# Moving the output copies, the row transposes and the root in a routed expert kernel

### Which function is being tuned?

```python
x = x + xattn(layernorm(x), ctx, ctx)
# expert layer on fx = layernorm(x), 4096 rows of 128
scores  = einsum('btd,nd->btn', fx, router_w) + router_bias          # 16 experts
topv, topi = top_k(scores, 2); weights = softmax(topv)
mag     = einsum('td,ndh->tnh', fx, bank_mag)                        # h = 256
freq    = einsum('td,ndh->tnh', fx, bank_freq)
hidden  = tanh(mag) * cos(softplus(freq) + 0.1 + bank_phase)
out_all = einsum('tnh,nhd->tnd', hidden, bank_down)
out     = sum over the two chosen experts of weight * out_all
out     = out * rsqrt(mean(out * out, -1) + 1e-6) * norm_w
x = x + out
```

### What was edited?

Expert stage: ACT copies both halves of the outputs (`take_outputs`) at the end of its list, behind both logarithms, where the first half stood ahead of `take_x(T + 1, 0)`. PE transposes the first half of the next group's rows (`turn_x(T + 1, ..., 0)`) ahead of both down projections, where it stood between them. Tail: the rows of `expert_outputs` are numbered position by position instead of batch by batch, in the table of row numbers and in the view that is loaded; the inverse root goes from POOL (`pow`) to ACT (`Ln`, then `Exp` with scale -0.5), with a table load of ACT ahead of the tail; DVE computes the variance of group g-1 ahead of the mix of group g.

```diff
 def output_rows():
-    return np.ascontiguousarray((k * TOK + b * P + s).reshape(P, B * K).astype(np.int32))
+    return np.ascontiguousarray((k * TOK + s * B + b).reshape(P, B * K).astype(np.int32))
...
-    yg_v = yg.rearrange("(k b s) f -> s k b f", k=K, b=B)
+    yg_v = yg.rearrange("(k s b) f -> s k b f", k=K, b=B)
...
@@ PE, tiles
+                if t_in(T, 0, NTG - 1):
+                    turn_x(T + 1, 1 - par, 0)
                 if last:
                     old = table(pe, te_i, T - 1, E - 1)
                     down(T - 1, 0, old)
-                if t_in(T, 0, NTG - 1):
-                    turn_x(T + 1, 1 - par, 0)
-                if last:
                     down(T - 1, 1, old)
@@ ACT, tiles
-                if last:
-                    take_outputs(T - 1, 0)
                 if t_in(T, 0, NTG - 1):
                     take_x(T + 1, 0)
                 if first:
                     act.preload_act_table_set("natural_log")
                     for h in range(2):
                         logarithm(T, par, h)
                 if last:
+                    take_outputs(T - 1, 0)
                     take_outputs(T - 1, 1)
...
+            act.preload_act_table_set("natural_log_exp_and_others")
+
@@ ACT, results
+                if t_in(g, 1, NG + 1):
+                    wait_apart(act, (s["rms_var"], g))
+                    act.activation(batch(rs3, g - 1, GRP), batch(sse, g - 1, GRP), ACT.Ln).then_inc(s["rms_log"], 1)
+                    wait_apart(act, (s["rms_log"], g))
+                    act.activation(batch(rs3, g - 1, GRP), batch(rs3, g - 1, GRP), ACT.Exp, scale=-0.5).then_inc(s["rms_done"], 1)
                 if t_in(g, 0, NG):
                     ...
@@ DVE, results
+                if t_in(g, 1, NG + 1):
+                    (sse of group g - 1, moved from below)
                 if t_in(g, 0, NG):
                     (mix of the two outputs, as before)
-                if t_in(g, 1, NG + 1):
-                    (sse of group g - 1)
@@ POOL, results
-                if t_in(g, 1, NG + 1):
-                    root(s["rms_var"], s["rms_done"], batch(rs3, g - 1, GRP), batch(sse, g - 1, GRP), g - 1)
```

More of the change, by code:

```diff
@@ L226, in build @@
             theta_sum turns_done theta_done hid_done down_done o_copied
-            y_done sq_done rms_var rms_done yn_done out_ready out_done""".split()
+            y_done sq_done rms_var rms_log rms_done yn_done out_ready out_done""".split()
         s = {n: sem(n) for n in names}
@@ L1055, in results @@
             def results(g, par):
+                if t_in(g, 1, NG + 1):
+                    dve.wait_ge(s["sq_done"], GRP * g)
+                    dve.scalar_tensor_tensor(out=batch(sse, g - 1, GRP), in0=batch(ss, g - 1, GRP), scalar=1.0 / P,
+                                             in1=batch(eps_of, g - 1, GRP), op0=ALU.mult, op1=ALU.add).then_inc(s["rms_var"], 1)
                 if t_in(g, 0, NG):
@@ L1061, in results @@
                                                  in1=batch(o1, n), op0=ALU.mult, op1=ALU.add).then_inc(s["y_done"], 1)
-                if t_in(g, 1, NG + 1):
-                    dve.wait_ge(s["sq_done"], GRP * g)
-                    dve.scalar_tensor_tensor(out=batch(sse, g - 1, GRP), in0=batch(ss, g - 1, GRP), scalar=1.0 / P,
-                                             in1=batch(eps_of, g - 1, GRP), op0=ALU.mult, op1=ALU.add).then_inc(s["rms_var"], 1)
                 if t_in(g, 2, NG + 2):
@@ L1079, in _ @@
             pool.wait_ge(s["consts_in"], 16)
-            def root(var_sem, rstd_sem, out_, in_, count):
-                pool.wait_ge(var_sem, count + 1)
-                pool.tensor_tensor(out_, in_, halfneg[:, 0:GRP], ALU.pow).then_inc(rstd_sem, 1)
             def roots(G):
```

### Where does the old version spend its time?

The page is one execution under the profiler, slowest core; times in us unless marked ns, Lnnn a source line. Parts: engine busy times, 40 slices in busy tenths (PEclk is TensorE's granted clock), DMA queues, the critical chain, the costliest instruction groups (busy, mean ns, idle before and its releaser), DMA issues.

```text
span 432.1 us, 12442 instructions
## 1 busy us (share of the span) xinstructions
PE 258.0 (60%) x4062; PEld 232.5 (54%) x4063; DVE 300.6 (70%) x774; ACT 219.4 (51%) x427; POOL 239.2 (55%) x233
## 2 busy tenths in 40 slices
PE   0487886775987686330177878878898877410000
PEld 0376775664776575320076878877797776410000
DVE  5667879787989887329215897788779868602892
ACT  1342553434335353164038889789888978302420
POOL 2333335758486675757300177668666775670792
PEclk9997967698587969555559999999999999565555
DMA  7225454536364931116376736756676570106732
GB/s 244 83 76 174 109 172 126 171 112 182 85 183 116 323 79 62 39 38 140 76 232 220 224 110 240 257 160 201 231 245 182 175 257 30 35 7 192 224 96 73
DMA packets 69722, 64.62 MB, mean 150 GB/s; under 512 B 7785, under 2 KB 53136, under 8 KB 69680
## 3 DMA queue, kind: packets, MB, share of 16 engines
q1 hardware_dynamic: 63920, 55.00, 42.2%
q0 software_dynamic: 4608, 8.54, 6.0%
q10 hardware_dynamic: 1152, 0.54, 0.6%
HBM read 31.30 MB, written 12.81 MB: 102 GB/s over the span
## 4 chain that ended last, share of the span: by engine, by line
issue 24%; DVE 21%; PE 16%; POOL 12%; DMA 9%; SPq 9%; ACT 6%; DVEq 1%; POOLq 1%; ACTq 0%
PE ps L456 5%; POOL routed_rows L1110 5%; SPq L392 4%; PE ps L566 4%; DVE ca L1007 3%; DMA routed_rows<-rowb,slots 3%; POOL expert_outputs L1139 2%; DMA ca<-expert_outputs 2%; DVE hb L1024 2%; DVE turned L805 2%; DMA xt<-routed_rows 2%; SPq L397 1%; DVE turn L1013 1%; DVE ca L987 1%; PE ps L445 1%
## 5 line engine op out<-in xcount | busy, mean ns | idle before, releaser
L1139 POOL DMA_INDIRECT expert_outputs<-ob,oid x80 | 95.6, 1195 | 71.3 <-ACT ob L700 49.9
L557 PE MATMUL ps<-xtT,wst 128*128 128x128 f32 x640 | 80.3, 283 | 15.6 <-DVE ca L987 8.2
L557 PEld LDWEIGHTS ps<-xtT,wst 128*128 128x128 f32 x640 | 76.2, 196 | 18.6 <-issue 12.3
L1110 POOL DMA_INDIRECT routed_rows<-rowb,slots x56 | 55.4, 989 | 44.5 <-issue 34.3
L600 ACT COPY turned<-ps 32x128 f32<-32x128 f32 x128 | 32.8, 256 | 69.2 <-PE ps L437 67.6
L456 PE MATMUL ps<-turned 128*128 128x128 f32 x256 | 51.7, 366 | 12.9 <-issue 10.3
L456 PEld LDWEIGHTS ps<-turned 128*128 128x128 f32 x256 | 44.9, 265 | 16.0 <-issue 12.0
L566 PE MATMUL ps<-wdn,hb 128*128 x320 | 42.8, 291 | 14.5 <-DVE hb L1024 14.5
L566 PEld LDWEIGHTS ps<-wdn,hb 128*128 128x128 f32 x320 | 39.6, 202 | 16.9 <-issue 16.5
L987 DVE SCALAR_TENSOR_TENSOR ca<-ps,phT 128x512 f32<-128x512 f32 x40 | 27.3, 684 | 19.0 <-PE ps L557 17.2
L1090 POOL TENSOR_TENSOR rstd<-ve,halfneg 128x8 f32<-128x8 f32 x10 | 16.7, 1666 | 24.3 <-DVE ve L779 24.3
(11 more groups left out here) (126 smaller groups left out, 590.3 us busy)
## 6 DMA issues: line engine op xcount, KB each, us to landing
wst<-wmf SPq DMA_DIRECT2D x80, 256.0 KB
turned<-in_v_blocks SPq DMA_DIRECT2D x32, 256.0 KB, 2.8
xt<-routed_rows SPq DMA_DIRECT2D x80, 66.0 KB
xa<-in_x SPq DMA_DIRECT2D x8, 256.0 KB
masked<-in_ctx SPq DMA_DIRECT2D x16, 128.0 KB, 3.1
cs<-in_ctx SPq DMA_DIRECT2D x32, 64.0 KB, 2.5
masked<-expert_outputs SPq DMA_DIRECT2D x8, 256.0 KB, 3.5
ca<-expert_outputs SPq DMA_DIRECT2D x8, 256.0 KB, 4.2
```

The lines of the kernel that those rows point to most:

```text
L557: mm = pe.matmul(ps[:, 2 * q + k, (2 * i + c) * P:(2 * i + c + 1) * P], wst[p][:, w:w + P], xtT[h][:, (2 * q + i) * P:(2 * q + i + 1) * P] ...
L1110: pool.indirect_dma_start(xg, bass.IndirectOffsetOnAxis(ap=slots[is_last(R)][:, c:c + 1], axis=0), rowbs[is_last(R)][:, c * ROW:(c + 1) * ...
L1139: pool.indirect_dma_start(yg, bass.IndirectOffsetOnAxis(ap=oid[par][:, t:t + 1], axis=0), ob[:, t * P:(t + 1) * P], None, bounds_check=K * ...
```

### How long did it take before?

| what | value |
|---|---|
| median of three runs | 433.49 us (430.32 to 434.35) |
| profiled execution | 433.95 us, span 432.1 us |
| mean granted clock of TensorE, share of full speed | 0.804 |
| PE, DVE, ACT, POOL busy, share of the span | 60%, 70%, 51%, 55% |
| output scatters (L1139), POOL, x80 | 95.6 us busy, 1195 ns each; POOL idle before them 71.3 us, 49.9 us of it until ACT's `ob` copy (L700) |
| reload of mixed outputs (L412), 16 transfers of 256 KB | median 3.5 and 4.2 us to landing |

### Did it help?

Change in run time: +6.6%.

| | before | after |
|---|---|---|
| median | 430.65 us (10 runs, 428.21 to 434.76) | 461.17 us (10 runs, 456.60 to 465.98) |
| ratio after to before | | 1.0661, 95% interval 1.0607 to 1.0716 |
| profiled execution, its span | 433.95 us, 432.1 us | 460.75 us, 458.9 us |
| of the span: up to the first row-number copy (`oid`) | 217.8 us | 212.0 us |
| from there to the first reload of outputs (expert stage) | 172.1 us | 208.1 us |

The kernel is slower by 30.5 us by the medians. Some executions, four of the changed kernel among them (464.1 us and more), ran in a slower state of the chip, and the ratio compares only the others: by it the kernel is slower by 28.5 us. By stages, the expert stage grew by 36.0 us and the tail shrank by 3.4 us.

A forecast was written before the change was run, and what follows sets the result against it. The prediction took a loop from output copy through row-number copy, row loads, transposes and logarithms to bound the expert stage, 19.4 us a period against 14.7. Sum: 433.5 + 33 + 3 - 7 = 462 us, between 447 and 474.

The forecast's parts named there:

- this loop: Expert stage: output copy, row-number copy, row loads, transposes, logarithms, output copy; 7.2 + 7.6 + 4.6 = 19.4 us a period against 14.7.
- the loop closes seven times: Expert stage, groups 1 to 8: each period 4.7 us longer, 33 us in all.
- TensorE's clock: Expert stage: PE stalls some 5 us ahead of the transposes; its lowered clock may add half a microsecond a period, 3 us.
- the 1.44 us that ScalarE used to wait ahead of the output copy: Expert stage: the new ACT order saves this wait, 13 us over nine groups if nothing else bound.
- the gain of the tail: Tail: DVE's own steps, about 2.4 us a group, set the pace instead of 3.1 us; 7 us less with a shorter last chain.
- The total of 462 us: Whole kernel: 433.5 + 33 + 3 - 7 = 462 us; slower by over 1% given 0.90.
- The way in which it would have been faster: Expert stage: row loads well before transposes, loop never binds; 13 us and 7 us saved, 414 us; faster by over 1% 0.07.

### Why was the prediction right, and where a step was mis-sized?

The main cause of the slowdown is a dependence that closes on itself within one period of the expert stage. A group's first output copy on ScalarE releases GpSimd's four scatters and then its copy of row numbers; that releases the loads of the rows of a later group; their transposes on TensorE release ScalarE's row copy; and with the output copies moved behind the row copy, the table load and the logarithms, the next output copy waits for all of it. The period of the stage went from 14.7 to 19.8 us, which over seven periods is 35.5 us; TensorE waited 34.1 us in seven waits for rows where it had waited 1.9 us, and the stage grew by 36.0 us. With the row-number copy moved ahead of the four scatters in the changed kernel, and nothing else, the wait fell to 0.8 us and the kernel from 461.2 to 437.8 us. With the output copies alone moved in the kernel before, the loop closed as well and the kernel took 470.5 us; with the transposes alone moved, it closed through the down projection, and the kernel took 464.9 us (one execution each).

Point by point:

- The prediction held that this loop would close, from rows of the kernel before: 7.2 us from output copy to row-number copy, 7.6 us from there to the transposes, 4.6 us through the logarithms, 19.4 us. In the trace after, the three links are 7.1, 7.5 and 5.2 us in the mean of seven periods, 19.8 us together. This step was right, and it made the outcome.
- It held that the loop closes seven times and costs 33 us, and TensorE's clock 3 us more: 36 us against a measured 36.0 us. The count and the sum were right. The split was a little off: the first two links came out 0.1 us shorter each, and the third longer than the clock was allowed for.
- It counted at nothing the 1.44 us that ScalarE used to wait ahead of the output copy, as the loop binds. Right: in the changed kernel ScalarE waits 29.3 us for transposes ahead of its row copies, where it had waited 1.5 us.
- It held that TensorE's clock falls while TensorE idles, and adds about half a microsecond a period. It falls, and the price was, if anything, a little higher. After the last product ended at 308.87, TensorE idled until 315.66, and the windows of that time show it (window, length, busy time and count of PE, PEld, DVE, ACT and POOL, granted clock, DMA share, GB/s):

```profile
309.00:311.00 2.00, 0.00 (x0) 0.00 (x0) 2.00 (x3) 1.82 (x2) 1.77 (x1) 1.00 0.04 7
311.00:313.00 2.00, 0.00 (x0) 0.00 (x0) 2.00 (x4) 0.00 (x0) 1.89 (x1) 0.72 0.63 153
313.00:315.00 2.00, 0.00 (x0) 0.00 (x0) 0.66 (x1) 0.00 (x0) 1.39 (x3) 0.50 0.76 166
...
319.00:321.00 2.00, 2.00 (x11) 2.00 (x11) 1.10 (x1) 1.72 (x3) 0.00 (x0) 0.50 1.02 376
321.00:323.00 2.00, 2.00 (x15) 2.00 (x15) 0.82 (x2) 0.58 (x1) 0.55 (x1) 0.72 0.45 163
```

  The clock goes from 2.4 to 1.2 GHz in the window from 311 to 313, with TensorE idle, and back in that from 321 to 323, when it has been nearly always busy since 315.66. By that the transposes took 1.12 instead of 0.67 us and the first down projection 3.79 instead of some 2.05 us. The projection ended just after the logarithms (at 320.9 and 320.7), so that the loop lost about 0.8 us in such a period: it had 4.5 us from transposes to output copy in the period in which the transposes still ran at full clock (295.91 to 300.41), and 5.3 us in this one. In the six periods with a lowered clock this link took 4.9 to 5.4 us, together 4.5 us more than six times 4.5 us, where 3 us were forecast; not all of that need be the clock, as up to 0.9 us passed between the transposes and the down projection in which TensorE waited for nothing that the profile shows. The slow clock follows from the stall and adds to it; it does not explain it. The Trainium skill, "TensorE: Matmul & The Clock Gate", Part 1, says that half clock is the state of rest and that activity lifts it; these windows agree (0.50 with TensorE idle, 1.00 again from 323 on).
- The step that missed is the gain of the tail. The prediction took 7 us off, on the ground that VectorE's own work, 2.4 us a group, would set the pace once the loads came in longer pieces and GpSimd had only additions left. The loads did drop out: VectorE waited for the first of them and then for none. But from the fourth group on the groups came 3.2 us apart, no faster than the mean of 3.1 us before; only the first ones came quicker, so that the mean was 2.75 us. From the first mixes to the last that gave 2.4 us, the end behind them 1.3 us, and the start lost 0.3 us: the tail shortened by 3.4 us. With the tail of the change alone the kernel took 427.0 us, a ratio of 0.988 (0.977 to 0.999). What held VectorE up is GpSimd's addition. In the timeline of the changed kernel:

```profile
433.76 2.14 DVE L1069 SCALAR_TENSOR_TENSOR masked<-ca,ratio,masked  x4
433.94 1.29 POOL L1158 TENSOR_TENSOR masked<-masked,xa  x1 [1.93 <-DVE masked L1075]
...
436.95 2.14 DVE L1069 SCALAR_TENSOR_TENSOR masked<-ca,ratio,masked  x4
437.16 1.26 POOL L1158 TENSOR_TENSOR masked<-masked,xa  x1 [1.93 <-DVE masked L1075]
```

  An addition starts 0.2 us after each group's mixes, and the four mixes take 2.14 us where they took 1.14 us in the groups without one. With the addition cut to 8 of its 512 columns, all mixes took 1.14 us a group, the groups came 2.3 to 2.8 us apart and the tail was 7.3 us shorter; a part of that is the additions' own time at the end. The rows of the tail before already had this (a group of mixes of 2.13 us at 412.10), and it was read over. The Trainium skill, "SBUF — State Buffer", section "SBUF: two separate sides", says that a VectorE operation with two SBUF inputs and a GpSimd operation that reads SBUF shut each other out for a whole instruction; the longest mix, 1.35 us against a median of 0.35, agrees with that.
- The total of 462 us (its terms add up to 462.5), against 461.2 measured, is closer than its terms, and that is luck. It stood on a median before of 433.5 us; ten runs gave 430.65. That is 2.8 us less, and the missing 3.6 us of the tail go the other way. With the measured terms the sum would be 430.65 + 36.0 - 3.4 = 463.3 us; the 2.1 us from there to the median are less than the untouched first stage varies (212.0 to 217.8 us). The change by itself was forecast at 28.5 us (29 us by its terms) and measured at 30.5 us by the medians, 28.5 us by the ratio of 1.066.
- The way in which it would have been faster, with the loads so early that the loop does not bind, did not happen. The loads of rows that the chain of waits names landed in 1.9 to 2.5 us, and in 2.0 to 2.5 us before. The scatters did not get quicker: they took 1248 ns each where it was 1195 ns.

What is not settled: with the loop cut, the changed kernel was still 0.9% slower than the kernel before (interval 0.35 to 1.5%), though its tail is 3.4 us shorter. Its expert stage took 182.2 us against 172.1 us. In the kernel before, the early row-number copy by itself cost about 5 us of stage (177.1 us, ratio 1.016, interval 1.006 to 1.025), because it waits for scatters to land. By the profiles some 5 us are then left for the new order, though the one with the loop cut is of an execution 1 us above its median; by the timed runs nearly nothing is left, as 1.6% for the early copy less 0.8% for the tail is 0.8%. The trace shows ScalarE's second output copy waiting 21.7 us in all for scatters of the group before, which now go out late and together (6.0 us in all with the early copy in the old order), but no run separated this from the rest. An order of the copies with a further buffer for outputs or row numbers was not tried.

### What carries over to other kernels?

When an instruction is moved in one engine's list, follow what it releases through all the engines until it comes back to the same list, and add up the durations of that way: if it comes back within one pass of the loop and the sum is longer than the period, the sum is the new period, however idle the engines are. To take away a short wait by putting other work first is only safe if that other work does not itself wait for what the moved instruction releases. And for a step that VectorE does at the same time as GpSimd, take the duration from rows where both are at work, not from the quickest rows.

### What did the runs show of the hardware?

- VectorE's mixes of 128x128 float32 from two SBUF tensors took 0.35 us alone, and up to 1.35 us when GpSimd's addition of 128x512 (1.26 us) had started ahead of one. With the addition cut to 8 columns a tail of 38.8 us was 7.3 us shorter; 2.9 us of that lie between the first group's mixes and the last, 2.0 us in the last eight multiplications, and a part of the rest is the additions' own time.
- The inverse root of 128x4 values took 0.41 us as two ScalarE operations of 0.205 us each, against 1.0 to 2.8 us as a power on GpSimd.
- With the rows of successive positions 32 apart instead of side by side, the scatters of the outputs left the expert stage as it was (171.9 against 172.1 us), and the loads back, in pieces of 2 KB instead of 512 bytes, landed in 3.1 and 3.4 us (median) instead of 3.5 and 4.2 us.
